# Softplus step-size arithmetic of a selective-scan block moved from VectorE to GpSimd, with its cast and stacking steps placed later

## The edit

The five VectorE operations of each half become five GpSimd operations. The two of them that had a constant operand were fused on VectorE (`scalar_tensor_tensor`); their constant part is now a separate ScalarE operation each, so that GpSimd gets plain two-operand operations. The cast of delta to its upper part (ScalarE), the write of delta x u and the stacking are issued one to two steps later.

```diff
+SIZE_STEPS = ((18, 19, 20, 20, 21), (4, 5, 6, 7, 8))
+UPPER_AT, WRITE_AT, STACK_AT = (21, 8), (20, 7), (21, 9)
...
# SyncE
-                    if scan and q == 5:
+                    if scan and q == WRITE_AT[1]:
                         write_du(b, par, 1)
-                    if scan and q == 7:
+                    if scan and q == STACK_AT[1]:
                         stack(b, 1)
...
-                        if q == 19:
+                        if q == WRITE_AT[0]:
                             write_du(b + 1, 1 - par, 0)
-                        if q == 21:
+                        if q == STACK_AT[0]:
                             stack(b + 1, 0)
...
# ScalarE
                 def logarithm(f, c):
-                    wait(a, act_chain, f, 4 * c + 4)
-                    nc.scalar.activation(sl[:].bitcast(F32), sv[:], ACT.Ln).then_inc(s_ln.sem, 1)
+                    wait(a, act_chain, f, 5 * c + 4)
+                    nc.scalar.activation(sl[:].bitcast(F32), sv[:], ACT.Ln).then_inc(act_chain.sem, 1)
+                    nc.scalar.activation(sv[:], sv[:], ACT.Identity, bias=minus_one[:, 0:1]).then_inc(size_pieces, 1)
+                    wait(a, act_chain, f, 5 * c + 5)
+                    nc.scalar.activation(sl[:].bitcast(F32), sl[:].bitcast(F32), ACT.Identity, bias=minus_ln_one[:, 0:1]).then_inc(size_pieces, 1)
...
-                        if q == 6:
+                        if q == UPPER_AT[1]:
                             upper(b, 1)
...
-                        if q == 20:
+                        if q == UPPER_AT[0]:
                             upper(f, 0)
...
# GpSimd
+            def size_step(lc, f, c, uc, n):
+                value = sl[:].bitcast(F32)
+                if n in (0, 1):
+                    p.wait_ge(size_pieces, 4 * f + 2 * c + n + 1)
+                if n:
+                    lc.wait()
+                if n == 0:
+                    lc.step(nc.gpsimd.tensor_tensor(sv[:], sv[:], sw[:].bitcast(F32), ALU.subtract))
+                elif n == 1:
+                    lc.step(nc.gpsimd.tensor_tensor(value, value, sv[:], ALU.subtract))
+                elif n == 2:
+                    lc.step(nc.gpsimd.tensor_tensor(value, sr[:], value, ALU.add))
+                elif n == 3:
+                    nc.gpsimd.tensor_tensor(sv[:], value, uc[:], ALU.mult).then_inc(s_delta.sem, 1)
+                else:
+                    wait(p, s_hi, f, c + 1)
+                    nc.gpsimd.tensor_tensor(sl[:], value, sw[:].bitcast(F32), ALU.subtract).then_inc(s_lo.sem, 1)
...
                     if scan:
                         if q in POOL_IN[b]:
                             inflow(p, nc.gpsimd, b, par, q, 1)
+                        for n in steps_at(SIZE_STEPS[1], q):
+                            size_step(lc, b, 1, u[par][1], n)
+                    if front:
+                        for n in steps_at(SIZE_STEPS[0], q):
+                            size_step(fc, f, 0, u[1 - par][0], n)
+                    if scan:
                         if q - 2 in POOL_HC[b]:
                             times_c(p, nc.gpsimd, b, par, q - 2, 1)
...
# VectorE: rounding, log1p, step_sizes, step_times_u and lower go,
# with their calls at steps 4, 5, 7 (half 1) and 18, 19, 21 (half 0)
-                    if scan and q == 4:
-                        rounding(lc, b, 1)
-                    if scan and q == 5:
-                        step_sizes(lc)
...
-                        if q == 4:
-                            log1p(lc)
-                        if q == 5:
-                            step_times_u(lc, u[par], 1)
-                        if q == 7:
-                            lower(b, 1)
...
```

More of the change, by code:

```diff
@@ L1161, in stage_c @@
         dstk = [ctx.enter_context(nc.sbuf_tensor(f"dstk{j}", [DC, L], F32R)) for j in range(4)]
-        ones, ln_one, eps = (early.take([C, 1]) for n in range(3))
+        ones, ln_one, minus_ln_one, minus_one, eps = (early.take([C, 1]) for n in range(5))
         st2, st3 = (early.take([C, 24]) for i in range(2))
@@ L1206, in stage_c @@
         bank_read = [sem(f"bank{i}_read") for i in range(SPARE)]
-        s_ln = Signal(sem("softplus_ln"), 2)
         s_delta = Signal(sem("delta_done"), 2)
@@ L1233, in stage_c @@
         tail_chain = sem("tail_chain")
-        act_chain = Signal(sem("c_act_chain"), 8)
-        late_chain = sem("late_chain")
-        FRONT_LINKS, TAIL_LINKS, LATE_LINKS = 6, 3, 3
+        act_chain = Signal(sem("c_act_chain"), 10)
+        size_chain = sem("size_chain")
+        size_pieces = sem("size_pieces_ready")
+        FRONT_LINKS, TAIL_LINKS, SIZE_LINKS = 3, 3, 3
         block = ctx.enter_context(nc.Block())
@@ L1483, in inverse @@
                 inverse_rows(nc, env, 1, n, rot[n % 2]).then_inc(s_rot, 1)
-            t.wait_ge(ready, 3)
+            t.wait_ge(ready, 4)
             def skip_term(b, c, uc):
@@ L1647, in _ @@
         def _(a):
-            a.wait_ge(ready, 3)
+            a.wait_ge(ready, 4)
             nc.scalar.activation(ln_one[:], ones[:], ACT.Ln).then_inc(ready, 1)
+            a.wait_ge(ready, 5)
+            nc.scalar.activation(minus_ln_one[:], ln_one[:], ACT.Identity, scale=-1.0).then_inc(ready, 1)
+            a.wait_ge(ready, 6)
             def turn(b, use, front=False, scan=False, tail=False):
@@ L1683, in exponential @@
                     wait(a, s_duw, f, c * 16)
-                    wait(a, act_chain, f, 4 * c + 2)
+                    wait(a, act_chain, f, 5 * c + 2)
                     nc.scalar.activation(sw[:].bitcast(F32), sw[:].bitcast(F32), ACT.Exp, scale=-1.0).then_inc(act_chain.sem, 1)
-                    wait(a, act_chain, f, 4 * c + 3)
+                    wait(a, act_chain, f, 5 * c + 3)
                     nc.scalar.activation(sv[:], sw[:].bitcast(F32), ACT.Identity, bias=1.0).then_inc(act_chain.sem, 1)
                 def logarithm(f, c):
-                    wait(a, act_chain, f, 4 * c + 4)
-                    nc.scalar.activation(sl[:].bitcast(F32), sv[:], ACT.Ln).then_inc(s_ln.sem, 1)
+                    wait(a, act_chain, f, 5 * c + 4)
[3 more added lines that the diff above has]
+                    nc.scalar.activation(sl[:].bitcast(F32), sl[:].bitcast(F32), ACT.Identity, bias=minus_ln_one[:, 0:1]).then_inc(size_pieces, 1)
                 def upper(f, c):
@@ L1767, in _ @@
             nc.gpsimd.memset(ones[:], 1.0).then_inc(ready, 1)
+            nc.gpsimd.memset(minus_one[:], -1.0).then_inc(ready, 1)
             for w in range(2):
                 nc.gpsimd.memset(env["prod"][1][w][:, :, :, NF:FPAD], 0.0).then_inc(s_pad, 1)
-            p.wait_ge(ready, 3)
+            p.wait_ge(ready, 4)
+            def size_step(lc, f, c, uc, n):
[15 more added lines that the diff above has]
+                    nc.gpsimd.tensor_tensor(sl[:], value, sw[:].bitcast(F32), ALU.subtract).then_inc(s_lo.sem, 1)
             def turn(b, use, front=False, scan=False, tail=False):
                 par = b % 2
+                f = b + 1
+                fc, lc = Chain(p, size_chain, SIZE_LINKS, 2 * f), Chain(p, size_chain, SIZE_LINKS, 2 * b + 1)
                 for q in range(NSCAN):
@@ L1785, in turn @@
                                 tap_product(nc.gpsimd, d, n).then_inc(s_mul[1].sem, 1)
+                if front:
+                    assert fc.n == SIZE_LINKS, fc.n
+                if scan:
+                    assert lc.n == SIZE_LINKS, lc.n
             turns(p, turn)
@@ L1807, in multiply @@
                 times_spectrum(nc, env, 1, n, spec[n % 2], s_prod)
-            v.wait_ge(ready, 4)
+            v.wait_ge(ready, 6)
             def turn(b, use, front=False, scan=False, tail=False):
@@ L1813, in turn @@
                 f, d = b + 1, b - 1
-                fc, tc, lc = Chain(v, front_chain, FRONT_LINKS, f), Chain(v, tail_chain, TAIL_LINKS, d), Chain(v, late_chain, LATE_LINKS, b)
+                fc, tc = Chain(v, front_chain, FRONT_LINKS, f), Chain(v, tail_chain, TAIL_LINKS, d)
                 xf, uf, af = x2[1 - par], u[1 - par], acc[1 - par]
@@ L1841, in normalise @@
                     nc.vector.tensor_scalar(out_ap, in_ap, st[:, 14:15], st[:, 18:19], ALU.subtract, ALU.mult).then_inc(g["normed"].sem, 1)
[L1843 to L1868, removed]
                 def tap(d, n):
@@ L1957, in turn @@
                             normalise(fc, g2, "var2", seq[:, KCONV - 1:], x2[1 - par][:], st2)
[L1958 to L1961, removed]
                         if q == 21:
-                            lower(f, 0)
                             if b < 0:
@@ L1974, in turn @@
                     assert tc.n == TAIL_LINKS, tc.n
-                if scan:
-                    assert lc.n == LATE_LINKS, lc.n
             turns(v, turn)
```

## The program it belongs to

```python
dt_lin = dt @ W_dt.T + b_dt
delta = softplus(dt_lin + b_dt)                   # the step sizes
# per pixel t, for 192 channels x 16 states, A = -exp(A_log):
h = exp(delta[t][..., None] * A) * h + (delta[t] * u[t])[..., None] * B[t][:, None, :]
y[t] = einsum('bdn,bn->bd', h, C[t])
```

## The kernel as it stood

| | |
|---|---|
| median of 3 runs | 546.21 us |
| span of the profiled execution (slowest core, core 5) | 544.3 us |
| spans of the 8 cores in it | 529.3 to 544.3 us |
| DVE busy | 398.9 us, 73% |
| PE busy | 405.2 us, 74% |
| ACT busy | 223.3 us, 41% |
| POOL busy | 166.2 us, 31% |
| scan on DVE, L1821, into PSUM | x42, 2287 ns each |
| product with C on DVE, L1362 | x42, 1222 ns each |
| chain of waits, largest shares | DVE 31%, PE 19%, issue 8% |

### One profiled run, no edit

The page is one execution under the profiler, slowest core; times in us unless marked ns, Lnnn a source line. Parts: engine busy times, 40 slices in busy tenths (PEclk is TensorE's granted clock), DMA queues, the critical chain, the costliest instruction groups (busy, mean ns, idle before and its releaser), DMA issues.

```text
span 544.3 us, 4382 instructions; the slowest of 8 cores (529.3 to 544.3 us)
## 1 busy us (share of the span) xinstructions
PE 405.2 (74%) x1429; PEld 193.0 (35%) x1429; DVE 398.9 (73%) x450; ACT 223.3 (41%) x302; POOL 166.2 (31%) x105
## 2 busy tenths in 40 slices
PE   2439898898788599996658793788156787889776
PEld 1115465222337333962222221222013433335443
DVE  3677334466765741147999999899999999974996
ACT  3547534698521323417725664655243211301000
POOL 0300000221300000004252555645225365870562
PEclk9999767898779789557678976858666898999989
DMA  7850600030000000336535694873363964001500
GB/s 151 176 125 2 145 1 0 11 95 1 1 1 0 2 1 10 78 94 168 133 107 148 148 221 111 203 179 78 106 163 89 248 155 116 0 0 28 174 0 30
DMA packets 17169, 47.61 MB, mean 87 GB/s; under 512 B 4749, under 2 KB 6571, under 8 KB 16927
## 3 DMA queue, kind: packets, MB, share of 16 engines
q1 hardware_dynamic: 17147, 47.34, 35.2%
HBM read 31.53 MB, written 2.62 MB: 63 GB/s over the span
## 4 chain that ended last, share of the span: by engine, by line
DVE 31%; PE 19%; issue 8%; ACT 3%; DMA 2%; SPq 1%; POOLq 1%; POOL 0%; DVEq 0%; ACTq 0%
DVE delta_rows L1821 12%; DVE late L1310 6%; PE delta_rows L173 4%; PE spare L1512 3%; DVE late L1362 3%; PE ysum L1501 3%; PE ysum L1593 1%; PE ysum L183 1%; PE spare L1593 1%; DVE late L1821 1%; PE delta_rows L1609 1%; DVE early L1858 1%; ACT delta_rows L1703 1%; DMA late<-du_scratch 1%; PE spare L1543 1%
## 5 line engine op out<-in xcount | busy, mean ns | idle before, releaser
L1346 POOL TENSOR_TENSOR late<-late,early 128x1024 f32<-128x1024 f32 x45 | 94.2, 2105 | 164.7 <-DMA late<-du_scratch 75.1
L1821 DVE TENSOR_TENSOR_SCAN delta_rows<-delta_rows,late 128x1024 f32<-128x1024 f32 x42 | 96.1, 2287 | 5.2 <-ACT delta_rows L1703 5.2
L1703 ACT ACTIVATE delta_rows<-delta_rows,w_nega 128x1024 f32<-128x1024 f32 x48 | 52.1, 1087 | 109.1 <-PE delta_rows L1609 108.9
L1609 PE MATMUL delta_rows<-dstk,w_sel 96*128 96x512 f32 x96 | 45.4, 561 | 60.0 <-DVE late L1362 54.9
L1362 DVE TENSOR_TENSOR late<-delta_rows,early 128x1024 f32<-128x1024 f32 x42 | 51.3, 1222 | 1.2
L1609 PEld LDWEIGHTS delta_rows<-dstk,w_sel 96*128 96x128 f32 x96 | 18.6, 232 | 94.5 <-DVE late L1362 73.4
L1310 POOL TENSOR_TENSOR late<-late 128x768 f32<-128x768 f32 x20 | 38.6, 1951 | 27.6 <-DVE late L1929 18.3
L590 DVE SCALAR_TENSOR_TENSOR early<-early,late,h 96x512 f32<-96x512 f32 x24 | 17.7, 738 | 36.8 <-ACT early L797 36.7
L1310 DVE TENSOR_TENSOR late<-late 128x768 f32<-128x768 f32 x30 | 43.7, 1488 | 0.0
L1501 PE MATMUL ysum<-late,w_ysel 128*32 128x512 f32 x192 | 41.3, 776 | 0.7 <-DVE late L1362 0.7
L1593 PE MATMUL spare<-late,w_eye 128*128 128x384 f32 x100 | 37.5, 516 | 4.5 <-DVE late L1310 4.1
(11 more groups left out here) (228 smaller groups left out, 688.2 us busy)
## 6 DMA issues: line engine op xcount, KB each, us to landing
late<-du_scratch SPq DMA_DIRECT2D x48, 512.0 KB, 5.8
dstk<-early SPq DMA_DIRECT2D x16, 192.0 KB, 3.7
early<-late SPq DMA_DIRECT2D x21, 128.0 KB, 2.4
late<-late SPq DMA_DIRECT2D x4, 567.0 KB
early<-bc_scratch SPq DMA_DIRECT2D x4, 512.0 KB, 7.3
late<-late SPq DMA_DIRECT2D x4, 504.0 KB, 5.3
du_scratch<-early SPq DMA_DIRECT2D x4, 384.0 KB, 3.1
late<-late SPq DMA_DIRECT2D x2, 697.5 KB, 7.8
```

Of the source, the lines that this page charges most:

```text
L1346: engine.tensor_tensor(hs[q % 6][:], du[q % 3][:], bst[par][:], ALU.mult).then_inc(s_dbu[k].sem, 1)
L1609: mm = nc.tensor.matmul(pd[q % 2][:, half(h)], sel, dstk[j][:, half(h)], start=True, stop=True)
L1703: nc.scalar.activation(pd[q % 2][:], pd[q % 2][:], ACT.Exp, scale=env["nega"][:, c * NG + g:c * NG + g + 1]).then_inc(s_da.sem, 1)
L1821: nc.vector.tensor_tensor_scan(state(img, q)[:], pd[q % 2][:], hs[q % 6][:], 0.0, ALU.mult, ALU.add).then_inc(s_h.sem, 1)
```

## Timing with the edit

The kernel now needs 1.2% more time.

The changed kernel took 555.96 us (median of 15 runs, 549.94 to 559.38) against 548.02 us of the kernel before in 15 runs (544.12 to 552.67). The ratio is 1.012, 95% interval 1.009 to 1.015: slower by 1.2%. VectorE's busy time fell from 398.9 to 374.6 us, GpSimd's went from 166.2 to 222.8 us.

What follows compares the result with a forecast made beforehand. VectorE was taken to bound the kernel from 250 to 450 us, GpSimd where the moved work lands. Gains summed to 11 us, less 3 us absorbed by later waits on transfers and TensorE: 546 - 8 = 538 us, range 529 to 547 us.

Steps and rivals of the forecast that it cites:

- One of its two-operand operations takes 2.1 us: GpSimd around a half: each operation with two operands was taken to last 2.1 us, a length read from the kernel before.
- The eleven operations: GpSimd in five steps around a half: five products with B, five new operations, about one product with C, 23 us.
- VectorE bounds the stage: From 250 to 450 us VectorE is busy 8.19 to 10.00 us of every 10, so it sets the pace there.
- the 25 us that the prediction expected in three halves: VectorE's step-size work in the three halves within the bounded stretch, some 25 us of 31.2; not all was to come back.
- GpSimd becomes the bound where the work lands: Around a moved half GpSimd needs 23 us against VectorE's remaining 17.5 us, so only part of the gain returns.
- ScalarE's two new operations: GpSimd's first new operation waits for two more ScalarE operations of about 1.1 us, also ahead of the next exponential.
- turn 0, half 1: Scan steps of turn 0 around half 1: about 2.5 us gained, with GpSimd as the bound.
- end of turn 0, half 0 of image 1: Around that half: about 1 us gained, since the gates and the stacking hold the next turn's start anyway.
- turn 1, half 1: Scan steps of turn 1: nearly all of the 7.5 us removed from VectorE should show.
- the first half "buys nothing": Front of image 0, where VectorE mostly waits for TensorE: moving its share of about 6 us gains nothing.
- The slower case: Late stacking holds up step 12 and the next turn, about 550 us; slower by over 2% had chance 0.04.

## Looking back

### Why the prediction was wrong

The prediction was 538 us, 1.5% faster; the change made the kernel 1.2% slower, 555.96 against 548.02 us. That is 2.7 points off: 1.2 of them go away with the 8 bytes, and another 1.1 with the spacing of the step-size tiles.

**The main cause of the measured loss is not the moved arithmetic but the addresses.** Two new one-column constants push u, the gates, B and C 8 bytes on. GpSimd's product with B, 45 times in all, then takes 2.35 us instead of 2.00 us. With the whole change kept and the constants put into unused columns, so that the old addresses come back, the ratio is 1.000 (0.997 to 1.003). With nothing but two unused columns added to the kernel before it is 1.007 (1.003 to 1.012). The step of the prediction that failed first is "One of its two-operand operations takes 2.1 us", a length taken from the kernel before for a program with another layout. The arithmetic's own operations showed both lengths too: in the changed kernel four of five took 2.35 us. The eleven operations that the prediction counted around a half at 23 us take 25.5 us at these lengths. With the four step-size tiles shifted against each other, so that four of five take 2.00 us, the change is faster than the kernel before, 0.989 (0.985 to 0.993).

**That VectorE bounds the stage, so that nearly all of the time taken from it shows,** held less than its busy shares of 8.19 to 10.00 us in 10 let one think. From the first to the last scan, in us (means of 8 cores; the last two columns say which wait ended the idle time):

| | length | VectorE busy | idle | for GpSimd's product with B | for ScalarE's exponential |
|---|---|---|---|---|---|
| before | 227.2 | 219.9 | 7.3 | 0.2 | 5.0 |
| before, with two unused columns | 232.5 | 226.3 | 6.3 | 0.3 | 4.2 |
| changed kernel | 229.8 | 202.6 | 27.2 | 11.1 | 12.5 |
| changed, old addresses | 224.1 | 199.4 | 24.7 | 6.7 | 14.2 |
| that, and step-size tiles set apart | 219.0 | 197.8 | 21.2 | 3.8 | 13.8 |
| changed, new operations cut to 64 columns | 218.0 | 197.8 | 20.2 | 2.4 | 14.1 |

The change takes 17.3 us of work off VectorE here and gives it 19.9 us of idle time. The 8 bytes act in two ways: 3.2 of their 5.7 us are longer operations of VectorE, and the rest is waiting. The fall of VectorE's whole busy time by 24 us looks like the 25 us that the prediction expected in three halves, but by luck: 29.9 us of work went in four halves, and about 7 us came back as longer operations.

**"GpSimd becomes the bound where the work lands"** was right for a part of it. In turn 0 scans wait for its product with B (2.41, 0.72 and 1.06 us in a row), 4.3 to 4.6 us apart. The wait for the exponential grew as well, from 5.0 to 12.5 us. Ahead of the scan of step 4 of turn 0 VectorE waits 1.5 us for it in every variant of the change and not at all before: ScalarE's two new operations stand ahead of that exponential. The prediction names them and gives them no term of their own; no run took them out alone. The prediction's terms were these, in us gained over the stretch from the scan of step 3 to that of step 12, or of step 16 to step 0 of the next turn (means of 8 cores):

| stretch | predicted | changed kernel | old addresses | that, and tiles set apart | new operations cut to 64 columns |
|---|---|---|---|---|---|
| turn 0, half 1 | 2.5 | -0.2 | 3.0 | 4.3 | 4.7 |
| end of turn 0, half 0 of image 1 | 1 | -1.7 | -1.5 | 0.5 | 0.1 |
| turn 1, half 1 | 7.5 | -0.8 | 1.6 | 4.4 | 4.3 |

**The term of turn 1 was mis-sized most**, and not only by the 8 bytes: 1.6 us of 7.5 at the old addresses. I counted that VectorE would lose 7.5 us of work and meet nothing new. It met GpSimd's unbroken run: two one-column operations of the group norm, together 2.0 us before, took 5.8 us on average (5.0 us at the old addresses), and the long one of them ended when the run ended. The normalisation took 5.0 us instead of 1.4. VectorE's idle time in this stretch grew from 0.6 to 4.9 us besides, and to 4.1 us even with the new operations cut to 64 columns. Contention was in the trace of before (VectorE's step-size operations took 1.17 to 2.92 us), and I had credited its removal without charging what other operations of VectorE would pay. By the Trainium skill, GPSIMD Engine Reference, Specifications, GpSimd shares its SBUF interfaces with VectorE, with contention for VectorE instructions that have two SBUF inputs or run in a 2-port mode. The trace agrees for the one-column subtraction, which has two inputs in SBUF, and for the products with C, whose one input is in PSUM and which stay at 1.22 us. The normalisation reads one tile of SBUF, and the trace does not tell the mode in which it ran.

**The end of turn 0** was to give 1 us, because the gates hold the next turn's start. They hold it fully: with the new GpSimd operations cut to 64 columns nothing came (0.1 us), as TensorE and ScalarE pass the gate banks back and forth ahead of the next exponential. With the full operations it costs 1.7 us, 1.5 us at the old addresses.

**That the first half "buys nothing"** was right, but it was also taken to cost nothing. From the start of the stage to the first scan the time went from 98.1 to 103.6 us on average over the cores. One part is a wait added on ScalarE: it made the load of the square root's table, 1.28 us, wait for TensorE's result instead of running ahead. With the wait moved to the constant's first use this time is 102.1 us, and the ratio is 1.006 (1.003 to 1.009) instead of 1.012 (1.009 to 1.015); the intervals meet, so about half a per cent is likely, not shown. The other part is the chain of the first half itself: on a core whose TensorE had its full clock, with both side effects of the change (addresses and wait) taken back, delta x u was written 18.1 us after the start of the inverse rows instead of 12.8, and the first scan started after 33.2 instead of 26.7 us. On cores at half the clock it started after 34.7 us with and without the move. No run changed that chain by itself. Most of the 5.5 us stands on cores whose TensorE had the full clock before: where it had half of it, the time from the start of the stage is 102.0 us before and 103.6 us in the changed kernel. Why none of the changed kernel's cores has the full clock there stays open.

**With both side effects taken back**, old addresses and the wait moved, the change is worth nothing that can be measured: 0.997 (0.993 to 1.001) against the predicted 0.985. The 0.989 with the tiles set apart lies near the prediction in part by luck: the scan stage gained 8.2 us, where the prediction had 8 us in all, but from other terms, as the table shows. **The slower case** was looked for in late stacking at step 12 and given 550 us. That wait hardly grew: ahead of the scan of step 12 of turn 0 it is 2.2 us before, 3.1 us in the changed kernel and 2.4 us at the old addresses. (Only the stacking of half 1 moves, from step 7 to 9; that of half 0 stays at step 21.) The loss came through addresses that the text never looked at, and the range of 529 to 547 us was far too narrow for a layout that moves.

### What to carry to other kernels

When a diff adds or resizes a tile in an arena, compare the minimum duration of operations that the diff doesn't touch: here a shifted minimum meant a changed address, and a shifted mean alone meant contention. Before moving work from VectorE to GpSimd, list the small operations that VectorE will run beside it, since each can wait until the neighbour's run of operations ends. A high busy share does not say that time taken from the engine comes back: look which wait would end last without it. A constant's wait belongs at its first use, for at the start it may push another wait ahead of a table load.

### What the runs showed of the hardware that was not expected

- A GpSimd float32 operation with two SBUF inputs of 1024 columns takes one of two lengths where nothing disturbs it, 2.00 or 2.35 us, and moving tiles by a few bytes is enough to change it. Second input minus first, as the program lays the tiles out (for the product with B this takes both arenas to start at the same place modulo 32 bytes), modulo 32 bytes: 0, 12 and 16 gave 2.35 us; 4, 8, 20 and 24 gave 2.00 us. The rule behind that, and whether the output counts, is open. The Trainium skill, GPSIMD Engine Reference, "Elementwise — side-by-side cycle accounting", gives about 2.6 cycles an element for two inputs; at its 1.2 GHz that is an estimate of 2.2 us for 1024 columns. The runs show a value on each side of it, 2.00 and 2.35 us.
- A VectorE subtraction of 96x1, 0.15 us when undisturbed, took 5.1 to 6.3 us on seven cores of the changed kernel and ended within 0.02 us of the end of GpSimd's run of back-to-back operations. On the eighth core the one-column operation behind it took 6.44 us.
- TensorE's granted clock through the inverse rows (L173) is full on some cores and half on others; on two cores of the kernel before it fell from full to half about 2 us into them. On core 0 of the kernel before it was 1.00 (2.4 GHz) and the rows took 13.5 us to the next stage; on core 0 of the changed kernel it was 0.50 (1.2 GHz) and they took 20.3 us. The stretches are given as start:end length, then busy times, and the clock third from the end; kernel before, then changed:

```profile
215.00:225.00 10.00, 10.00 (x119) 10.00 (x119) 4.23 (x5) 7.02 (x8) 0.00 (x0) 1.00 0.44 109
```
```profile
225.00:235.00 10.00, 10.00 (x65) 10.00 (x64) 1.37 (x2) 6.53 (x6) 4.16 (x2) 0.50 0.43 104
```

In the profiles of the four kernels whose table load waits (32 cores) no core had the full clock there; in the four without (the kernel before, the two columns alone, and the two with the wait moved) 11 of 32 had it. In the 10 us ahead of the rows both of these cores had the full clock, with TensorE busy for 9.68 of 10 us (205 to 215 us, kernel before) and 10.00 of 10 us (210 to 220 us, changed). That the 1.3 us of delay decide this is a reading of eight profiles, not an experiment on the clock.
